# The statistics' matmuls in four steps of their own, the router first in VectorE's tiles, four first loads in flight

**Trace summary.** How to read it: one execution, slowest core, us unless ns; L and a number is a source line. 1 busy time by engine, 2 the same in 40 slices (tenths; PEclk the granted TensorE clock), 3 DMA queues, 4 the chain that set the end, 5 groups by cost and what they waited for, 6 DMA issues and landing times.

```text
span 4765.6 us, 206025 instructions
## 1 busy us (share of the span) xinstructions
PE 4402.3 (92%) x86720; PEld 2466.4 (52%) x86720; DVE 3820.3 (80%) x8955; ACT 2904.4 (61%) x4719; POOL 2434.0 (51%) x2052
## 2 busy tenths in 40 slices
PE   3889999999999999999899999989999899999996
PEld 2445555555555545555455555545555455555552
DVE  6778888888888878888788888878888787888872
ACT  3556666666666666666566666656666566666654
POOL 2445555455555545555455454545555454555552
PEclk9999999999999999999999999999999999999999
DMA  6558888798788878888788887988888788887865
GB/s 169 145 130 221 235 224 233 207 239 226 210 233 213 236 213 226 230 219 233 209 237 221 217 230 210 240 215 218 225 213 226 211 231 214 216 234 195 209 175 174
DMA packets 351295, 1019.90 MB, mean 214 GB/s; under 512 B 74672, under 2 KB 93328, under 8 KB 350352
## 3 DMA queue, kind: packets, MB, share of 16 engines
q1 hardware_dynamic: 350352, 1006.35, 79.7%
HBM read 258.43 MB, written 134.22 MB: 82 GB/s over the span
## 4 chain that ended last, share of the span: by engine, by line
PE 64%; DVE 21%; issue 10%; POOL 3%; DMA 1%; ACT 1%; SPq 0%; POOLq 0%; ACTq 0%; DVEq 0%
PE p_dil L866 18%; PE p_v L856 18%; PE p_l L856 9%; PE p_w L847 7%; PE p_pool L876 7%; DVE w_px L560 6%; DVE logit L554 4%; PE p_misc L824 3%; POOL base L769 2%; DVE w_px L563 2%; PE p_misc L837 1%; DVE image L589 1%; POOL base L766 1%; DVE image L573 1%; DMA seams<-norm 1%
## 5 line engine op out<-in xcount | busy, mean ns | idle before, releaser
L759 POOL TENSOR_TENSOR norm<-scaled,norm 128x512 f16<-128x512 f32 x1024 | 1134.9, 1108 | 1949.6 <-ACT norm L684 1932.9
L718 ACT ACTIVATE rw<-p_w 128x512 f32<-128x512 f32 x1536 | 863.2, 595 | 1547.4 <-PE p_w L847 1534.6
L856 PE MATMUL p_v<-seams,w_v 128*32 128x512 f16 x9216 | 1136.0, 390 | 0.0
L856 PE MATMUL p_l<-norm,w_l 128*32 128x512 f16 x9216 | 1099.4, 380 | 38.0 <-DVE image L589 23.2
L856 PE MATMUL p_v<-norm,w_v 128*32 128x512 f16 x9216 | 1132.6, 390 | 1.4 <-issue 1.3
L866 PE MATMUL p_dil<-dil_wins,w_v 128*32 128x512 f16 x18432 | 1110.6, 382 | 10.4 <-issue 10.4
L856 PE MATMUL p_l<-seams,w_l 128*32 128x512 f16 x9216 | 1100.9, 380 | 5.9 <-issue 5.9
L674 ACT ACTIVATE scaled<-image,coef 128x512 f32<-128x512 f32 x1024 | 829.2, 810 | 67.6 <-POOL norm L759 45.2
L684 ACT ACTIVATE norm<-image,coef 128x512 f16<-128x512 f32 x1024 | 824.6, 805 | 2.7 <-DMA seams<-norm 2.7
L769 POOL TENSOR_TENSOR base<-base,rw 128x512 f32<-128x512 f32 x512 | 660.2, 1289 | 297.3 <-DVE rw L612 276.6
L876 PE MATMUL p_pool<-seams,w_pool 128*32 128x512 f16 x6144 | 763.6, 380 | 0.7 <-issue 0.7
(11 more groups left out here) (90 smaller groups left out, 5487.0 us busy)
## 6 DMA issues: line engine op xcount, KB each, us to landing
seams<-norm SPq DMA_DIRECT2D x832, 325.0 KB, 5.3
dil_wins<-norm SPq DMA_DIRECT2D x1856, 130.0 KB, 3.5
image<-in_x SPq DMA_DIRECT2D x256, 512.0 KB, 5.7
out_y<-image SPq DMA_DIRECT2D x256, 512.0 KB, 3.9
xs<-in_x SPq DMA_DIRECT2D x472, 256.0 KB, 6.3
seams<-norm SPq DMA_DIRECT2D x192, 260.0 KB, 4.3
dil_wins<-norm SPq DMA_DIRECT2D x192, 97.5 KB, 3.1
seams<-norm SPq DMA_DIRECT2D x192, 65.0 KB, 4.1
```

The source lines that it names most:

```text
L718: nc.scalar.activation(rw[m][:], p_w[spread_bank(k % TU, m)][:], ACT.Copy, scale=UNSCALE[m]).then_inc(rw_ready, 1)
L759: nc.gpsimd.tensor_tensor(dst[:, :, LO, :], scaled[layer][:], dst[:, :, HI, :], ALU.subtract).then_inc(lo_ready[layer], 1)
L856: last = mm(dst[b * C:b * C + C, :, :], weights[:, kw, wp, tap * C:tap * C + C], rows, start=m == 0, stop=m == len(todo) - 1)
```

**Old kernel.**

- median of 3 runs: 4770.05 us (4764.08 to 4771.17)
- the profiled execution's own time: 4767.38 us, span 4765.6 us
- busy: PE, DVE, ACT, POOL: 4402.3 us (92%), 3820.3 us (80%), 2904.4 us (61%), 2434.0 us (51%)
- mean granted TensorE clock: 0.979 of full speed
- DMA queue q1: 79.7% of 16 engines' span
- copies `seams<-norm`, x832, 325.0 KB each: 5.3 us from issue to landing (median)
- chain that ended last: PE, DVE, issue: 64%, 21%, 10%

**Reference program.**

```python
def _gn(v, G=16, eps=1e-5):
    g = v.reshape(B_, G, C_ // G, H_, W_)
    m = jnp.mean(g, axis=(2, 3, 4), keepdims=True)
    s = jnp.var(g, axis=(2, 3, 4), keepdims=True)
    return ((g - m) / jnp.sqrt(s + eps)).reshape(v.shape)

def _forward(x, ...):
    g = jnp.mean(x, axis=(2, 3))                        # the gate, one vector for each image
    h = jax.nn.relu(g @ gw1.T + gb1)
    glog = h @ gw2.T + gb2
    slog = jnp.einsum('bchw,nc->bnhw', x, sw) + sb[None, :, None, None]   # the router, for each pixel
    weights = jax.nn.softmax(glog[:, :, None, None] + slog, axis=1)
    w = ...                                             # the two largest of four, normalized
    out = x * w[:, 0:1]
    out = out + _conv2d(x, k1, kb1, 1) * w[:, 1:2]
    out = out + _conv2d(x, k2, kb2, DIL) * w[:, 2:3]
    out = out + _avgpool3x3(x) * w[:, 3:4]
    return out

x = x + _forward(_gn(x), ...)                           # layer 0
x = x + conv3x3(_gn(x), weight) + bias                  # layer 1
```

**Patch.** Statistics of x are now taken 22 units ahead and not 20. The four matmuls for the next image's x get a step each (u = 10, 11, 12, 13), behind the dilated convolution of the step's first tile, and TensorE's waits for VectorE's part of each stand at the top of a later step. The two matmuls for layer 0's output stand behind the first tile's pooling and behind the second tile's first convolution. VectorE's order in a tile is given by name: the residual comes first, then two stages of the router, and the pooling's product no longer comes behind the last router stages of the second tile. ScalarE and GpSimd split layer 1's tiles one tile later than before. The first loads go round four semaphores, so that each waits for the fourth before it and not the second.

```diff
--- before.py
+++ after.py
@@ -40,7 +40,8 @@
 SPLIT1 = 2
 LAG = 18
 X_AHEAD = 4
-STAT_AHEAD = 20
+STAT_AHEAD = 22
+X_LOADS = 4
 X_TILES = 3
 
 PADW = 2
...
@@ -224,6 +225,9 @@
             return copies_until(lambda v: 8 + 2 * splits_above(v) + 2 * splits_below(v), n, u)
 
         def x_count(g):
+            return 16 * (g // X_LOADS + 1)
+
+        def stored_count(g):
             return 16 * (g // 2 + 1)
 
         def place(g):
...
@@ -265,22 +269,24 @@
 
             return (3 * t + m - 1) % 2
 
-        def stats_of_x_end(s):
+        X_END = 2 * NU - STAT_AHEAD
+
+        def x_event(s, after):
 
             n, u = place(s)
-            return has(s) and u == 2 * NU - STAT_AHEAD and n + 1 < NS
-
-        def stats_of_out0_end(s):
-
-            return s % NU == 0 and 0 < s <= G
+            return n + 1 if has(s) and u == X_END + after and n + 1 < NS else None
+
+        def out0_event(s):
+
+            return s // NU - 1 if s % NU == 0 and 0 < s <= G else None
 
 
         @block.sync
         def _(sp):
             def load_x(g):
                 n, u = place(g)
-                need(sp, x_in[g % 2], x_count(g) - 16)
-                sp.dma_start(image[:, image_q(g), :], x[n, :, bass.ds(u * QU, QU), :]).then_inc(x_in[g % 2], 16)
+                need(sp, x_in[g % X_LOADS], x_count(g) - 16)
+                sp.dma_start(image[:, image_q(g), :], x[n, :, bass.ds(u * QU, QU), :]).then_inc(x_in[g % X_LOADS], 16)
 
             loads = 0
             for k, (dst, src) in enumerate(small):
...
@@ -356,7 +362,7 @@
                                  image[:, image_q(done), :]).then_inc(stored[done % 2], 16)
                 if STAT_AHEAD <= s + X_AHEAD < G:
                     if has(s + X_AHEAD - IMAGE_UNITS):
-                        sp.wait_ge(stored[s % 2], x_count(s + X_AHEAD - IMAGE_UNITS))
+                        sp.wait_ge(stored[s % 2], stored_count(s + X_AHEAD - IMAGE_UNITS))
                     load_x(s + X_AHEAD)
                 if STAT_AHEAD <= s + 1 + STAT_AHEAD < G:
                     n, u = place(s + 1 + STAT_AHEAD)
...
@@ -383,7 +389,7 @@
                 j = g * TU + t
                 n, u = place(g)
                 if g < STAT_AHEAD:
-                    dve.wait_ge(x_in[g % 2], x_count(g))
+                    dve.wait_ge(x_in[g % X_LOADS], x_count(g))
                     src = image[:, image_q(g, t), :]
                 else:
                     i = j - STAT_AHEAD * TU
...
@@ -495,6 +501,8 @@
                 nc.vector.tensor_copy(hid_rep[:], hid[:].to_broadcast([HID, P])).then_inc(sq_in[0], 1)
                 yield True
                 dve.wait_ge(stat_sum[0], 4 * n + 4)
+                if n > 0:
+                    dve.wait_ge(w_row_ready, (n - 1) * NU + X_END + 3)
                 nc.vector.tensor_tensor(rbias[n % 2][:], p_stat[:, 4:8], sb_sb[:], ALU.add).then_inc(gate_ready, 1)
                 yield True
 
...
@@ -620,22 +628,42 @@
             def nothing():
                 return iter(())
 
+            x_ends, x_gates, out0_ends = {}, {}, {}
+
+            def ends(s):
+
+                stages = {}
+                if x_event(s, 0) is not None:
+                    n = x_event(s, 0)
+                    x_ends[n], x_gates[n] = finish_stats(0, n), gate(n)
+                    stages.update(early=x_ends[n], late=x_ends[n])
+                if x_event(s, 1) is not None:
+                    stages.update(late=x_ends[x_event(s, 1)], late1=x_ends[x_event(s, 1)])
+                if x_event(s, 2) is not None:
+                    stages.update(late1=x_gates[x_event(s, 2)])
+                if x_event(s, 3) is not None:
+                    stages.update(late=x_gates[x_event(s, 3)])
+                if out0_event(s) is not None:
+                    n = out0_event(s)
+                    out0_ends[n] = finish_stats(1, n)
+                    stages.update(early=out0_ends[n], late=out0_ends[n], mid1=out0_ends[n], late1=out0_ends[n])
+                return stages
+
             def step(s):
                 router = router_stages(s + 2) if has(s + 2) else nothing()
-                x_end = stats_of_x_end(s)
-                ends = nothing()
-                if x_end:
-                    ends = itertools.chain(finish_stats(0, place(s)[0] + 1), gate(place(s)[0] + 1))
-                elif stats_of_out0_end(s):
-                    ends = finish_stats(1, s // NU - 1)
-                for t, pattern in enumerate(("rsprsfrmfrmfrmfxr", "sprsfrmrrmfrrrmx")):
+                stages = ends(s)
+                order = (("residual", "router", "router", "sum", "router", "router", "sum", "early", "product",
+                          "product", "router", "product", "router", "late", "x"),
+                         ("residual", "router", "router", "sum", "router", "router", "sum", "router", "product",
+                          "mid1", "router", "router", "product", "late1", "product", "x"))
+                for t in range(TU):
                     k = s * TU + t
-                    streams = dict(s=sum_stages(k - 1), p=residual(k - LAG * TU - 1), m=product_stages(k),
-                                   x=x_stage(s + STAT_AHEAD, t))
-                    for name in pattern:
-                        next({**streams, "r": router, "f": ends}[name], None)
+                    streams = dict(sum=sum_stages(k - 1), residual=residual(k - LAG * TU - 1),
+                                   product=product_stages(k), x=x_stage(s + STAT_AHEAD, t))
+                    for name in order[t]:
+                        next({**streams, **stages, "router": router}.get(name, nothing()), None)
                     assert all(next(stream, None) is None for stream in streams.values())
-                assert next(router, None) is None and next(ends, None) is None
+                assert next(router, None) is None
 
             for _ in finish_stats(0, 0):
                 pass
...
@@ -669,7 +697,7 @@
                 src = image[:, image_q(g, t), :]
                 act.wait_ge(coef_ready[layer], n + 1)
                 if layer == 0:
-                    act.wait_ge(x_in[g % 2], x_count(g))
+                    act.wait_ge(x_in[g % X_LOADS], x_count(g))
                 need(act, lo_ready[layer], j)
                 nc.scalar.activation(scaled[layer][:], src, ACT.Identity, bias=c[:, 3:4],
                                      scale=c[:, 2:3]).then_inc(scaled_ready[layer], 1)
...
@@ -684,20 +712,24 @@
                 nc.scalar.activation(norm[layer][:, norm_q(u, t), HI, PADW:PADW + W], src, ACT.Identity,
                                      bias=c[:, 3:4], scale=c[:, 2:3]).then_inc(hi_ready[layer], 1)
 
+            def split1(k):
+                g, t = divmod(k - 1 - (LAG - SPLIT1) * TU, TU)
+                if has(g):
+                    split_tile(1, g, t)
+
             def exps(g):
                 act.wait_ge(exp_in, g + 1)
                 nc.scalar.activation(expo[:], logit[:], ACT.Exp).then_inc(exp_done, 1)
 
             def weights_row(g):
-                n, u = place(g - 1)
                 act.wait_ge(tr_ready, g + 1)
                 need(act, pw_ready, 3 * TU * g)
                 if has(g + 1):
                     act.wait_ge(logits_ready, g + 2)
-                if stats_of_x_end(g - 1):
-                    act.wait_ge(gate_ready, n + 2)
-                if stats_of_out0_end(g - 1):
-                    act.wait_ge(stat_sum[1], 2 * n)
+                if x_event(g - 1, 0) is not None:
+                    act.wait_ge(sq_in[0], 4 * x_event(g - 1, 0) + 1)
+                if x_event(g - 1, 3) is not None:
+                    act.wait_ge(gate_ready, x_event(g - 1, 3) + 1)
                 nc.scalar.copy(w_row[:], p_tr).then_inc(w_row_ready, 1)
 
 
...
@@ -721,25 +753,26 @@
             def step(s):
                 for t in range(TU):
                     k = s * TU + t
-                    if t == 1 and stats_of_x_end(s):
-                        hidden(place(s)[0] + 1)
                     if has(s):
                         op_weights(k, 1)
                         op_weights(k, 2)
                         skip_path(k)
                         op_weights(k, 3)
-                    if t == 1 and has(s + 1):
+                    if t == 1 and x_event(s, 1) is not None:
+                        stats_root(0, x_event(s, 1))
+                    if t == 1 and x_event(s, 2) is not None:
+                        hidden(x_event(s, 2))
+                    if t == 1 and has(s + 1) and out0_event(s) is None:
                         weights_row(s + 1)
                     if has(s + SPLIT0):
                         split_tile(0, s + SPLIT0, t)
-                    if t == 0 and stats_of_x_end(s):
-                        stats_root(0, place(s)[0] + 1)
-                    if t == 0 and stats_of_out0_end(s):
-                        stats_root(1, s // NU - 1)
                     if t == 0 and has(s + 2):
                         exps(s + 2)
-                    if has(s - LAG + SPLIT1):
```

(62 more changed lines are left out.)

**Outcome.** Slower: a run takes 3.5% more time than it did.

The changed kernel takes 4936.38 us (median of 4, 4916.51 to 4948.4) against 4770.61 us before: a ratio of 1.0346, 95% interval 1.031 to 1.0382. It is slower by 3.5%, and lies above the range.

A forecast was written before the change was run, and what follows sets the result against it. The prediction took TensorE, busy 92% of the span, to bound the kernel, with most avoidable idle time at waits for VectorE. From 4770 us it took 125 gained and added 35 for the late split: 4680 us, range 4610 to 4785.

The forecast's parts named there:

- The gain: TensorE's avoidable waits for VectorE, the lower clock after them and the start: about 125 us won in all.
- the deduction: Layer 1's split one tile later: 0 to 0.3 us short a step, 35 us taken off for 240 steps.
- the matmuls for the statistics of x: TensorE's waits inside the run for the next image's statistics: 29.2 us at the mean's matmul, 19.2 at the hidden matmul.
- the clock: Dilated matmuls after idle stretches: 1.27 us for each of two waits in 15 images, another 38 us to go.
- the router: TensorE's transposes for the router's last result: 56.9 us of waits in 34 times, 35 us of it taken back.
- the start: Four loads in flight help little, perhaps 5 us, since VectorE's statistics follow the loads closely.
- the mean's wait: TensorE's wait at the mean's matmul: 74.6 us in 15 times, 45.4 at the start, 29.2 inside the run.
- the hidden matmul's: TensorE's wait at the hidden matmul: 22.1 us, 2.9 at the start, 19.2 inside the run.
- the earlier pooling product should bring GpSimd forward by up to 2 us, which leaves 0 to 0.3 us short a step: GpSimd's last operation, ending 3.0 us into the next step, comes earlier, so layer 1's seam copies are nearly in time.
- The 5.3 us: Seam copies' time to landing, added to GpSimd's end 3.0 us into the step, giving 8.3 us.
- its shortfall: Seam copies landing after layer 1's convolution is due about 7 us into the step: 0 to 0.3 us a step.
- The way to slower: GpSimd does not come forward, TensorE waits 0.8 us in 240 steps: 192 us lost, about 4837 us; slower's chance 0.19.

**Why the prediction was wrong.**

The prediction was 4680 us with a gain of 125 us and 35 us taken off for a late split; the changed kernel took 4936 us. The gain was right and the deduction was far too small: the late split cost 297 us (4936 against 4639 us with it put back) and not 35.

**The main cause.** Layer 1's split moved one tile later, so the copies of its seams, the rows that neighbouring bands share, land after layer 1's convolution is due, by 0.5 to 2.3 us in the four steps read. TensorE waited 309.6 us in 208 times for these copies, against 10.7 us in 7 times before. With the split put back (and the two statistics matmuls of layer 0's output with it), the kernel took 4639.31 us, 2.7% less than before the change, with 13.5 us of such waits. With the late split alone put into the kernel before, that one took 5247.4 us, 10% more. With GpSimd's low part moved ahead of its two additions and the split still late, the changed kernel took 4685.04 us.

**The gain: right, nearly term by term.** The prediction gave 48 us to the matmuls for the statistics of x, 38 us to the clock, 35 us to the router and 5 us to the start. With the split put back the gain was 4764 - 4639 = 125 us. In the spans, 4765.6 to 4633.2 us, it is 132 us. Inside the run the mean's wait fell from 29.2 to 44.9 - 40.9 = 4.0 us and the hidden matmul's by 19.2 us, 44 us together; the bias matmul's, which the prediction left out, fell from 9.6 to 0.6 us. TensorE's busy time for the same number of matmuls fell by 41.2 us (4402.3 to 4361.1). How much of this is the clock is not shown: the mean granted clock rose from 0.979 to 0.983 of full speed, and the share of full speed that is missing, taken over the two spans, is about 100 and 79 us, so an estimate from these rows is 21 us. That the whole 41 us come close to the 38 is then partly luck. The router's waits fell by 24 us (56.9 to 33.1) and not by 35. The wait before the first statistics matmul fell by 4.5 us (45.4 to 40.9).

**The step that failed: "the earlier pooling product should bring GpSimd forward by up to 2 us, which leaves 0 to 0.3 us short a step".** The prediction saw that the copies leave behind GpSimd's last operation, and that layer 1's convolution is due about 7 us into the step (6.85 in the step read). Two terms in it were mis-sized.

- GpSimd came forward by 0.9 us and not by 2. Its low part ended 3.0 us into the step before and 2.1 us into it now (2192.49 in a step that begins at 2190.41); with the split put back it is 2.1 us as well. The row that the prediction read had the bound in it: GpSimd stood idle for 1.16 us in front of its second addition, waiting for VectorE's pooling product, and no more than that could be won there. Once the product no longer held GpSimd, it ran without a gap from layer 0's low part on, which waits for ScalarE's split, which waits for the row of router weights and so for the second tile's last spreads. That low part began 2.67 us ahead of the step (2187.74), and 2.85 us ahead of it in the kernel before (2304.71 of 2307.56): 1.16 less 0.2 us are the 0.9.
- From GpSimd's end to the landing it took 6.7 us (2192.49 to 2199.17) and not 5.3. The 5.3 us were one copy's median from the start of its issue to its landing. But a step has two or three such copies, issued one behind the other, and the one that held TensorE in the step read was the third: its issue began 1.25 us after GpSimd's end (2193.74), and it landed 5.43 us later, though it moves only 65 KB. The Trainium skill, "DMA: Bandwidth & Descriptors", section "Anatomy of one DMA — SWDGE (gpsimd) path", fits 2.0 us and bytes / 436e3 for each DMA, on another issuing path, which for 325.0 KB is an estimate of 2.8 us and for 65 KB of 2.2 us; the trace has a median of 4.9 us for the first and 5.43 us for this copy of the second. By the page's figure the copies would have been in time, and by the trace they are not: the trace decides.

Together that is 1.1 us and 1.4 us on the 6.3 us (8.3 less 2) that the prediction had at best: the copies landed 8.8 us into the step, the convolution began 8.9 us into it, and it was 2.0 us late.

**Every step pays, and the clock comes on top.** The prediction charged its shortfall to each of 240 steps, and that was right, for a reason that it did not give. The spreads of the second tile stand behind layer 1's convolution of the first, so the chain that ends in the copies begins behind the convolution of the step before. A late convolution delays that chain as much as itself, and wins it no slack: four of these convolutions came 18.7 to 20.7 us apart, where steps of the kernel before are 17.6 us and steps with the split put back 16.6 us. The waits in front of them did not grow (2.03, 2.29, 0.51 and 1.94 us). The clock adds to it, though not each time, and the prediction had nothing for it: behind waits of 2.03 and 2.29 us the 36 matmuls of the convolution took 3.13 and 3.39 us, behind one of 1.88 us (at 2331.15 us) they took 2.14 us. From 2200.20 to 2203.50 us, behind the first of these, the granted clock was 0.51 of full speed, which is the lower of the two levels, 1.2 GHz. TensorE was busy 49 us longer than with the split put back (4410.3 against 4361.1, for the same number of matmuls), at a mean granted clock of 0.980 against 0.983, and idle 232 us longer (504.4 against 272.1).

The Trainium skill, "TensorE: Matmul & The Clock Gate", section "What's actually happening", names two levels, 1.2 GHz when idle or cold and 2.4 GHz when busy; the slower matmuls behind the longer waits agree with it.

**VectorE's order is not to blame.** VectorE now begins a tile with the residual, and idled 579.1 us for layer 1's convolution, against 90.1 us before and 237.6 us with the split put back. Most of that is a consequence of the late convolution: with this order and the split back the kernel is the fastest of all that were run.

**The way to slower had been named.** The prediction's strongest way to the other side was this one, priced at 0.8 us in each of 240 steps and 4837 us. The measured mean is 1.5 us in 208 times. It was put at a chance of 0.19, and the condition it named did not quite hold: GpSimd did come forward, by 0.9 us, and it was not enough, since the second term was short as well. The claim of 2 us was checked neither against the 1.16 us of idle time nor against what GpSimd's queue would wait for next.

**What stays open.** How much VectorE's new order gave back by itself was not run alone. The late split cost 483 us with the old order (5247 against 4764) and 297 us with the new (4936 against 4639, the two statistics matmuls of layer 0's output included), which fits a GpSimd that ends 0.9 us earlier, but it was not parted from the rest of the change. Why the 65 KB copy took 5.43 us to land, and another of 325 KB 9.39 us with the low part moved ahead, was not followed. Nor was it parted how much the loads, the four steps for x and VectorE's order each gave of the 125 us.

**What to carry to other kernels.**

Before work that feeds a transfer is moved later, write out the whole chain from it to its reader with each term from a row (the wait in the in-order queue, the issue of every copy and not of one, the landing, each engine's work in front) and compare it with the moment at which the reader is due; here two terms that were short by 1.1 and 1.4 us turned a margin of 0.6 us into a wait of 2.0 us. When a change takes away what holds an engine, it can win at most the idle time that the engine had there; look for the next thing that its queue waits for before counting on more. And if the chain begins behind its own reader of the round before, being late once gives it no slack, and every round pays the shortfall.

In an engine that works in order, put the operation that starts a transfer ahead of work that nobody waits for soon: moving one 1.1 us operation ahead of two additions was worth 251 us.

**What the runs showed of the hardware.**

Short waits, here of 2.0 us in the mean, cost TensorE more than their length. In the kernel before, the granted clock was 0.979 of full speed and the 86720 matmuls took 4402.3 us; with the late split alone put into it, TensorE waited 401.1 us in 203 times for the seam copies, the granted clock was 0.958 and the same matmuls took 4528.3 us, 126 us more beside the waiting itself.

A copy between rows of on-chip memory is not short because it is small: one of 65 KB took 5.43 us from issue to landing, the third of three issued in a row, and a 260 KB one in front of it 4.3 us.

VectorE's last stages of the router are far longer in the old order than in the new. The cast into `w_px` took 1112 ns in the mean before and 310 ns after, the stage ahead of it (`logit`) 861 and 275 ns; both stood in the chain that ended last before. In three steps of the kernel before (casts from 2305.99, 2399.89 and 2417.44 us, 1.18 us each) the cast began during GpSimd's first addition and ended 0.08 or 0.09 us after that addition did; in the changed kernel, at 2186.61 us, GpSimd was idle and the cast took 0.21 us. No run was made to show why.
